# Key maxima of an eight-core attention kernel: two of three key thirds joined by a relu of their difference on ScalarE and one add-and-maximum on VectorE

## What was changed

The keys of the last third, rounded for the first product, are replaced by their difference from those of the middle third, so the slot of that third holds score differences. For each tile the order of the three products is now difference, plain third, middle third. ScalarE reads the difference slot, applies relu and writes 480 columns to a buffer in SBUF (two buffers, in turn); VectorE takes the plain third's maximum as before, and then one instruction adds the relu to the middle third's scores and takes the maximum of the sums, since b + relu(c - b) = max(b, c). The cuts move by two columns, so that both thirds of the pair have 480.

```diff
-CUT = [0, 482, 964, NK]
+CUT = [0, 484, 964, NK]
+NPAIR = CUT[3] - CUT[2]
+DIFF, PLAIN, BASE = range(NTH)
+THIRD_OF = {DIFF: 2, PLAIN: 0, BASE: 1}
...
+def product_of(j, n):
+    return (j - 2, "N", n) if n < EARLY else (j - 1, "M", n)
...
-        mx, mmax, mr, mT = sb("mx", [P, NTH, MT]), ...
+        over = sb("over", [P, 2, NPAIR])
+        mx, mmax, mr, mT = sb("mx", [P, 2, MT]), ...
...
+                    elif kind in "MN" and i % NTH == DIFF:
+                        tile = i // NTH
+                        if MT * j + tile >= 2:
+                            before = (j, tile - 2) if tile >= 2 else (j - 1, MT + tile - 2)
+                            wait_read(act, *product_of(before[0], NTH * before[1] + BASE))
+                        wait_full(act, step, kind, i)
+                        done = nc.scalar.activation(over[:, (MT * j + tile) % 2, :], src[:, 0:NPAIR], ACT.Relu)
...
-                    nc.vector.tensor_copy(rounded(k_r[:, j % 2, third]), k32[:, third]).then_inc(k_round, 1)
+                    if i == THIRD_OF[DIFF]:
+                        nc.vector.tensor_tensor(rounded(k_r[:, j % 2, third]), k32[:, third], k32[:, CUT[1]:CUT[2]],
+                                                ALU.subtract).then_inc(k_round, 1)
+                    else:
+                        nc.vector.tensor_copy(rounded(k_r[:, j % 2, third]), k32[:, third]).then_inc(k_round, 1)
...
                 def maximum(step, kind, n):
                     i, part = n // NTH, n % NTH
-                    if n == 0 and step > STEPS[0]:
+                    j = INDEX[kind](step)
+                    if n == PLAIN and step > STEPS[0]:
                         dve.wait_ge(m_ready, prep(step))
+                    if part == DIFF:
+                        return
                     wait_full(dve, step, kind, n)
-                    now_read(nc.vector.tensor_reduce(mx[:, part, i:i + 1], slot_of(step, kind, n)[:, 0:CUT[part + 1] - CUT[part]],
-                                                     AX.X, ALU.max), step, kind, n)
+                    src = slot_of(step, kind, n)
+                    if part == PLAIN:
+                        now_read(nc.vector.tensor_reduce(mx[:, 0, i:i + 1], src[:, 0:CUT[1]], AX.X, ALU.max), step, kind, n)
+                    else:
+                        wait_read(dve, step, kind, NTH * i + DIFF)
+                        more = over[:, (MT * j + i) % 2, :]
+                        now_read(nc.vector.tensor_tensor_reduce(more, src[:, 0:NPAIR], more, 1.0, -3.0e38, ALU.add, ALU.max,
+                                                                mx[:, 1, i:i + 1]), step, kind, n)
...
-                        part = i % NTH
+                        part = THIRD_OF[i % NTH]
```

More of the change, by code:

```diff
@@ L46 @@
 UNITS = KT * QUADS
-CUT = [0, 482, 964, NK]
+CUT = [0, 484, 964, NK]
 NTH = len(CUT) - 1
+NPAIR = CUT[3] - CUT[2]
+assert CUT[2] - CUT[1] == NPAIR
+DIFF, PLAIN, BASE = range(NTH)
+THIRD_OF = {DIFF: 2, PLAIN: 0, BASE: 1}
 NE, NP_ = 3, 8
@@ L321, in pipeline @@
         qs = sb("qs", [D, 3, NQ], BF16)
-        mx, mmax, mr, mT = sb("mx", [P, NTH, MT]), sb("mmax", [P, MT]), sb("mr", [MT, P]), sb("mT", [MT, 3, P], BF16)
+        over = sb("over", [P, 2, NPAIR])
+        mx, mmax, mr, mT = sb("mx", [P, 2, MT]), sb("mmax", [P, MT]), sb("mr", [MT, P]), sb("mT", [MT, 3, P], BF16)
         oT, rden, heads = sb("oT", [P, QW]), sb("rden", [NQ, H]), sb("heads", [NQ, D])
@@ L380, in pipeline @@
         ones_bf, ones_ok, ones_in = kr.bitcast(BF16)[0:SH, 0:NK], sem("ones_ok"), sem("ones_in")
-        ones, ssq, desc_i = env["ones"], env["ssq"], env["desc_i"]
+        ones, ssq, desc_i = xsT[:, 0:P], env["ssq"], env["desc_i"]
         sim_r, sim_t, sim_bits = sb("sim_r", [D, FE]), sb("sim_t", [D, FE]), sb("sim_bits", [D, FE], mybir.dt.int32)
@@ L416, in _ @@
                 nc.vector.memset(ones_bf, 1.0).then_inc(ones_ok, 1)
-                nc.vector.memset(ones[:], 1.0).then_inc(init, 1)
+                nc.vector.memset(ones, 1.0).then_inc(init, 1)
                 nc.vector.memset(Qp[:], 0.0).then_inc(init, 1)
@@ L1026, in _ @@
                         pe.wait_ge(sim_sq, 1)
-                        nc.tensor.matmul(o_ps[:, 0:FE], ones[:], ssq[:], start=True, stop=True).then_inc(sim_sum, 1)
+                        nc.tensor.matmul(o_ps[:, 0:FE], ones, ssq[:], start=True, stop=True).then_inc(sim_sum, 1)
                     if step == 0:
@@ L1284, in build @@
         for name, shape in (("x_sb", [NQ, B * D]), ("ident", [P, P]), ("tg", [P, 2 * LAYERS]),
-                            ("ones", [P, P]), ("columns", [P, NCOLUMNS]), ("rows", [P, NROW]), ("ssq", [D, FE]),
+                            ("columns", [P, NCOLUMNS]), ("rows", [P, NROW]), ("ssq", [D, FE]),
                             ("desc_f", [NQ, FE]), ("desc_r", [NQ, E]), ("causal", [NQ, NQ]),
```

## The program it belongs to

```python
def _L0_xattn_ref(query, key, value, Wq, bq, Wk, bk, Wv, bv, Wo, bo):
    q = (query @ Wq + bq).reshape(B, Nq, NUM_HEADS, HEAD_DIM).transpose(0, 2, 1, 3)
    k = (key @ Wk + bk).reshape(B, Nk, NUM_HEADS, HEAD_DIM).transpose(0, 2, 1, 3)
    v = (value @ Wv + bv).reshape(B, Nk, NUM_HEADS, HEAD_DIM).transpose(0, 2, 1, 3)
    attn = jnp.einsum('bhqd,bhkd->bhqk', q, k) * SCALE
    attn = jax.nn.softmax(attn, axis=-1)          # needs a maximum over the 1444 keys
    out = jnp.einsum('bhqk,bhkd->bhqd', attn, v)
    return out.transpose(0, 2, 1, 3).reshape(B, Nq, QUERY_DIM) @ Wo + bo

x = x + jnp.tanh(g_xattn[0]) * _L0_xattn_ref(_layernorm(x, axis=-1), ctx_768, ctx_768, ...)
x = x + jnp.tanh(g_ffn[0]) * _L0_ffn_ref(_layernorm(x, axis=-1), ...)
x = x + jnp.tanh(g_xattn[1]) * _L1_xattn_ref(_layernorm(x, axis=-1), ctx_768, ...)
x = x + jnp.tanh(g_ffn[1]) * _L1_ffn_ref(_layernorm(x, axis=-1), ...)
```

## Where the time went without the edit

| | us |
|---|---|
| median of 3 runs | 566.75 (565.63 to 567.29) |
| the profiled execution, its own time | 565.18 |
| its span, slowest of 8 cores | 563.4 (cores 557.9 to 563.4) |
| TensorE matmul busy | 456.0 (81%) |
| TensorE weight load busy (overlaps matmul) | 333.1 (59%) |
| VectorE busy | 402.0 (71%) |
| ScalarE busy | 258.6 (46%) |
| GpSimd busy | 150.5 (27%) |

### Its profile

The page is one execution under the profiler, slowest core; times in us unless marked ns, Lnnn a source line. Parts: engine busy times, 40 slices in busy tenths (PEclk is TensorE's granted clock), DMA queues, the critical chain, the costliest instruction groups (busy, mean ns, idle before and its releaser), DMA issues. The chain is left out here.

```text
span 563.4 us, 13565 instructions; the slowest of 8 cores (557.9 to 563.4 us)
## 1 busy us (share of the span) xinstructions
PE 456.0 (81%) x5222; PEld 333.1 (59%) x5222; DVE 402.0 (71%) x980; ACT 258.6 (46%) x588; POOL 150.5 (27%) x127
## 2 busy tenths in 40 slices
PE   2694959896799879969798979868894886489996
PEld 0262537664576657757586758656573554367774
DVE  3999887886975898469849894938981324786663
ACT  0102345563544564436444653536562767255331
POOL 1714470151312422140406040602000002344410
PEclk9998698898879998999799989979996989579999
DMA  8759476476047602580178015900493760000000
GB/s 178 212 117 131 90 96 74 73 106 80 3 91 93 75 2 88 72 98 3 30 123 106 3 23 103 131 2 4 96 121 43 256 209 3 1 1 0 1 1 16
DMA packets 19750, 41.60 MB, mean 74 GB/s; under 512 B 11807, under 2 KB 12863, under 8 KB 18791
## 3 DMA queue, kind: packets, MB, share of 16 engines
q1 hardware_dynamic: 19687, 40.73, 42.8%
HBM read 30.82 MB, written 9.77 MB: 72 GB/s over the span
## 5 line engine op out<-in xcount | busy, mean ns | idle before, releaser
L612 ACT ACTIVATE probs<-scores 128x400 f32<-128x400 f32 (+1 forms) x384 | 175.9, 504 | 156.6 <-PE scores L1004 155.0
L688 DVE TENSOR_REDUCE mx<-slot 128x1 f32<-128x482 f32 (+1 forms) x312 | 191.7, 648 | 51.1 <-PE slot L924 50.2
L924 PE MATMUL slot<-k_r,Qm 128*128 128x482 f32 (+1 forms) x312 | 151.7, 524 | 11.8 <-DVE mx L688 7.7
L1004 PE MATMUL scores<-Qp,Kp 99*128 99x200 bf16 (+1 forms) x768 | 126.6, 265 | 2.9 <-ACT probs L612 2.7
L1018 PE MATMUL o_ps<-probs,V 128*9 128x100 f32 (+1 forms) x3072 | 92.1, 262 | 20.9 <-issue 20.9
L1004 PEld LDWEIGHTS scores<-Qp,Kp 99*128 99x128 bf16 (+1 forms) x768 | 62.5, 107 | 49.6 <-issue 25.0
L1018 PEld LDWEIGHTS o_ps<-probs,V 128*9 128x9 f32 (+1 forms) x3072 | 65.7, 94 | 41.6 <-issue 29.4
L924 PEld LDWEIGHTS slot<-k_r,Qm 128*128 128x128 f32 x312 | 65.7, 216 | 30.6 <-DVE mx L688 22.8
L494 POOL TENSOR_TENSOR key_space<-key_space 128x482 f32<-128x482 f32 (+1 forms) x24 | 26.6, 1107 | 124.6 <-DVE key_space L681 124.6
L507 POOL TENSOR_TENSOR Qm<-q,columns 128x1600 fp32r<-128x1600 f32 x8 | 23.0, 2872 | 136.8 <-DVE q L715 136.8
L561 ACT ACTIVATE V<-slot 128x256 f32<-128x256 f32 (+1 forms) x48 | 18.5, 386 | 44.1 <-PE slot L918 43.9
(11 more groups left out here) (213 smaller groups left out, 607.7 us busy)
## 6 DMA issues: line engine op xcount, KB each, us to landing
Kp<-kscr SPq DMA_DIRECT2D x48, 361.0 KB
kscr<-key_space SPq DMA_DIRECT2D x8, 1083.0 KB, 8.0
expert_space<-in_f_wgu SPq DMA_DIRECT2D x1, 4096.0 KB, 16.4
ctx<-in_ctxT SPq DMA_DIRECT2D x4, 541.5 KB, 14.8
expert_space<-in_f_w SPq DMA_DIRECT2D x1, 2048.0 KB, 19.1
Qp<-qscr SPq DMA_DIRECT2D x96, 12.5 KB
qscr<-qs SPq DMA_DIRECT2D x8, 75.0 KB, 4.3
rows<-in_rows SPq DMA_DIRECT2D x1, 266.0 KB, 7.7
```

Source lines behind the costliest of these rows:

```text
L612: nc.scalar.activation(probs[0:w, n % NP_], scores[0:w, n % NE, 0:QW], ACT.Exp).then_inc(exped, 1)
L688: now_read(nc.vector.tensor_reduce(mx[:, part, i:i + 1], slot_of(step, kind, n)[:, 0:CUT[part + 1] - CUT[part]], AX.X, ALU.max), step, kin ...
L924: last = nc.tensor.matmul(slot[:, 0:CUT[part + 1] - CUT[part]], rounded(Qm[:, j % 2, cols(i // NTH, P)]), rounded(k_r[:, j % 2, CUT[part]: ...
L1004: last = nc.tensor.matmul(scores[0:KW[n], unit % NE, cols(a, 2 * NQ)], Kp[0:ROWS + SH, nb, g, KS[n]:KS[n] + KW[n]], Qp[0:ROWS + SH, nb, co ...
```

## A guess before measuring

The prediction took TensorE and VectorE handing slots to each other to bound the steps, and VectorE alone the preparation. 6 us there and 26 us in seven steps made 567 less 32, 535, stated as 536 us, 8 in 10 between 520 and 556.

## Timing with the edit

The edit saved 1.5% of the run time.

| | before | after |
|---|---|---|
| median, us | 566.97 (4 runs) | 558.55 (4 runs) |
| ratio of after to before | | 0.985, 95% interval 0.981 to 0.988 |
| the profiled execution's own time, us | 565.18 | 559.62 |
| its span, slowest core, us | 563.4 | 557.8 |
| VectorE busy, us | 402.0 | 353.0 |

The change made the kernel 8.4 us faster, where 31 us were forecast. One run of the four, at 570.09 us with one die at a lower clock, is in the median of 558.55 us but left out of the ratio, by which the gain is 8.6 us.

The account below looks back on a forecast made before the run.

Parts of the forecast that it names:

- a sum of 32 us gained: Whole kernel: 6 us in the preparation plus 26 us in the steps, taken off 567 us.
- What left VectorE: VectorE's maxima: 104 of 312 leave at 0.648 us, 67 us; 3 us back for the joined instruction; 64 us net.
- the prediction's own share of a half: Steps: about half of the 7.6 us that VectorE saves in each counts as time saved, 3.7 us a step.
- The preparation: Before the first attention: 17 of 51 maxima leave, 11 us; with VectorE 95% busy, 6 us taken as gain.
- The steps: Seven steps, other 87 maxima: each some 7.6 us lighter on VectorE, 3.7 us a step counted, 26 us gained.
- one attention of 53 us: Stretch read from the profile before: TensorE busy 43.6 us, VectorE 38.5 and ScalarE 26.8, so none full by itself.
- the strongest way to the other side: ScalarE's order in 8 attentions: relus delay scores, say 1 us more each, giving 575 us; slower given 0.11.

## Looking back

### Why the prediction was wrong

The prediction was 536 us, from a sum of 32 us gained; the direction was right, the size was not. The measured time is 558.55 us against 566.97. The main cause: half of the time taken off VectorE was counted as time saved, but in the 372.9 us of the seven steps (from the start of the first attention to that of the last) TensorE lost only 36.4 us waiting for VectorE, and the change removed 5.4 of them.

**What left VectorE.** The prediction took 67 us of maxima off VectorE, put 3 us back for the joined instruction, at 0.68 us each, and had 64 us net. The joined instruction took 651 ns and a further 82 ns to read out its maximum, 0.73 us together, and VectorE's busy time fell by 49 us and not by 64, from 402.0 to 353.0. The mean of 648 ns of one reduction was also too much for what a removed one frees: in the kernel before, 312 of them were busy 191.7 us, 0.61 us each, because the records of neighbours overlap. At the prediction's own share of a half, the 15 us that VectorE was relieved less are worth some 7 us; the share itself missed by more.

**The preparation, 6 us forecast, 0.5 us come.** The first attention's shifts, its maxima on their way through a DMA store and a read-back to the score matmuls, did leave VectorE 6.1 us earlier. The step that failed is that VectorE, busy 95% of that stretch, was taken for all that sets its end. Right behind it stood DMA traffic that had not been priced: the store of the shifts was issued at 52.6 us in place of 58.7, and its read-back at 60.9 in place of 61.4, with every engine of the slowest core idle from 57.7 us on. The first scores also need the packed keys of their attention, six transfers of 361 KB, and the last of these landed at 61.0 us, against 61.2 before the change; most pieces of the store landed only with them. With the maxima nearly taken out the store came at 49.0 us, and the read-back still at 60.5. On a DMA queue of its own the store came through no sooner (10.6 us from its issue to the read-back) and the kernel took 562.98 us.

**The steps, 26 us forecast, 8.5 us come.** This is the larger miss, and the step that failed is the share. The prediction counted half of VectorE's saved time as time on the path, because TensorE and VectorE wait for each other. (What it read as one attention of 53 us is a part of a step of 58.4 us; the seven steps are 53.3 us each in the mean.) What the time could gain in the first place was not a share of VectorE's work, but what TensorE lost waiting for it: in the 372.9 us of the steps TensorE was busy 317.7 us and waited for VectorE 36.4 us in all. Nearly half of that, 16.9 us, was the wait at the end of each attention's maxima, 2.8 us each time in six attentions: the last product, its maximum, the maximum of maxima and the transpose, one behind the other. A third fewer maxima shorten that chain little; it is at 13.5 us after the change. So the 8.5 us are made up of 5.4 us of waits (36.4 down to 31.0) and 5.8 us of TensorE's busy time (317.7 down to 311.9, at a granted clock of 0.93 in place of 0.92; no run parts the clock from the rest), less 2.8 us by which TensorE's waits without a releaser rose (16.8 to 19.6); these are stops for which the profile shows nothing that ended them. VectorE's saved time turned into waits of its own for products, 51.1 us before its maxima grown to 91.6. And with all three thirds of the maxima cut to 16 columns, 141 us of VectorE's work gone, the kernel still took 552.18 us, 14 us less than before. A tenth of that VectorE time came off the kernel's time, not a half.

**ScalarE's relus.** The prediction had them at 0.66 us or less and off the path, and named as the strongest way to the other side that they delay the scores. They took 578 ns and cost nothing that could be measured: with the maximum of one third cut to 16 columns and no relu at all, the kernel took 558.08 us, as with the change.

**Why relief buys so little in this kernel.** The lines to see are these, from the slowest core after the change (start us, us, instruction, in brackets the idle time before it and its releaser):

```profile
416.46 0.70 PE L1048 MATMUL o_ps<-probs,V 128*9 128x100 f32 x24
416.96 0.08 DVE L718 DVE_READ_ACCUMULATOR2_ANT mx<- 128x1 f32 x1
417.08 0.18 DVE L722 TENSOR_REDUCE mmax<-mx 128x13 f32<-128x26 f32 x1
424.77 0.52 PE L1048 MATMUL o_ps<-probs,V 128*9 128x100 f32 x8 [7.61 <-issue]
```

TensorE stops in the middle of a row of matmuls, with no semaphore to wait for that the profile shows, and within half a microsecond the others have run dry; the core stands still for 7.6 us. The DMA share of that stretch, in two windows:

```profile
417.00:421.00 4.00, 0.16 (x8) 0.00 (x0) 0.23 (x3) 0.13 (x1) 0.00 (x0) 1.00 0.78 92
421.00:425.00 4.00, 0.23 (x8) 0.16 (x8) 0.00 (x0) 0.00 (x0) 0.00 (x0) 0.65 0.05 6
```

The traffic (share in the last column but one) runs out ahead of the matmuls' return. What arrives then is seen when the packets from 421.2 to 424.8 us are counted by queue (packets, MB, share):

```profile
q8 instruction: 1, 0.02, 3.4%
q14 instruction: 1, 0.01, 1.8%
q1 hardware_dynamic: 12, 0.00, 0.8%
```

The packet of queue 8, which the profile calls an instruction queue, has 16,384 bytes and runs from 421.2 to 423.2 us; TensorE goes on 1.6 us after its end. This is so at every stop: in the slowest cores of the ten kernels told of here, all 49 waits of TensorE without a releaser in the seven steps ended 1.2 to 1.9 us after the end of such a packet. Where no stop was, such a packet came 8.4 us behind the one before it (median); at all the stops it came 17 us or more behind. Queue 8 had 43 of these packets in the kernels with all matmuls, and 42 in those with 128 matmuls left out. In the kernel after the change the last packed keys landed within 1.1 us of its end at all four stops. So the stops are, by these traces, waits for TensorE's next instructions, which came through only as the key traffic ran out. With five of six key transfers left out from the third attention on, the stops fell from 16.8 to 0.1 us and the kernel before the change took 540.2 us, 27 us less than with them. Of the 23.7 us that its steps became shorter, 16.7 are stops and 7.4 are busy time of TensorE, at a granted clock of 0.95 in place of 0.92. That the traffic causes the stops is shown by that run. The Trainium skill, in Runtime: NRT & Kernel Launch, section Instruction fetch mechanics, says that a sequencer fetches its instructions in blocks over a DMA queue of its own and that the cost of passing from one block to the next is "mostly hidden". The trace agrees on the separate queue (43 packets of 16,384 bytes in queue 8); the 16.8 us in 373 are not hidden here, and the measurement decides.

The stops also explain much of two more measurements. Leaving out half of the experts in the sums of the first expert block, 13.3 us of matmuls, took 10.3 us off TensorE's busy time, and 8.8 us came back as longer stops (16.8 to 25.6); the kernel took 567.58 us, no less than before. Cutting all maxima to 16 columns took 19.7 us off the waits for VectorE and 9.3 us off TensorE's busy time, and 14.7 us came back as longer stops. An engine that is relieved gets sooner to a point whose time the traffic sets. The stops did not take the change's own gain, though: with five of the six key transfers left out the change is worth 8.9 us (540.2 to 531.27), and 8.4 us with all transfers made. In that pair of kernels the waits for VectorE fell from 36.4 to 30.6 us and TensorE's busy time from 310.3 to 305.9.

Left open: why the change together with the halved sums gained nothing (559.01 us), though the steps of its profiled run were 5 us shorter than with the change alone in the mean of the cores. On its slowest core, whose time counts, the stops were 33.0 us against 25.7 in the mean, and the granted clock was lower over the program, 0.900 in place of 0.912, but no run holds either by itself. Open is also how much of the fall of TensorE's busy time is the clock.

### What to carry to other kernels

A first bound on what relieving an engine can give is what the others lose waiting for it (here 36.4 us, where 141 us of relief gave 14): add up, from the waits, the time in which the engine with the fullest order waits for the one that is to be relieved, and part these waits into those for its throughput (single slots) and those for a chain of results (the end of a maximum), which less work hardly shortens. A stage in which one engine is 95% busy ends with the next thing behind it, so look for the transfers that land shortly before it does or behind it; here the packed keys landed at 61 us with and without the change. Waits that the profile gives no releaser, with all engines idle at once, are worth a look at the packets of the instruction queues, and a run with the traffic thinned out before anything else is tuned: here that traffic was worth 27 us, three times the change.

### What the hardware showed that was not expected

- An add and maximum in one VectorE instruction over 128x480, one operand in PSUM, runs in 651 ns, as a plain reduction of 484 columns does (657), with 82 ns more to read the result out.
- TensorE stood still for up to 8.3 us in the middle of a row of matmuls, with no releaser, while key transfers were under way or just done. Each such stop in the steps ended 1.2 to 1.9 us after a packet of 16,384 bytes of a queue of the kind "instruction" had come in, and with five of six key transfers left out the stops fell from 16.8 to 0.1 us a core.
- After the change, a store of 9.8 KB took 7 to 9 us until its read-back could be issued while 361 KB transfers were under way, and 8 to 11 us from another DMA queue, though its first piece landed within 0.9 us. In later attentions, where the packed keys had landed before it was issued, the same pair was 1.3 to 2.7 us apart.
